# Three PSUM banks for the down products, one for weight preparation, and the base of the result one step earlier

**Profiler page.** How to read it: one execution, slowest core, us unless ns; L and a number is a source line. 1 busy time by engine, 2 the same in 40 slices (tenths; PEclk the granted TensorE clock), 3 DMA queues, 4 the chain that set the end, 5 groups by cost and what they waited for, 6 DMA issues and landing times.

```text
span 1042.7 us, 15026 instructions
## 1 busy us (share of the span) xinstructions
PE 982.4 (94%) x5337; PEld 729.0 (70%) x5337; DVE 683.7 (66%) x1115; ACT 431.1 (41%) x1026; POOL 336.7 (32%) x443
## 2 busy tenths in 40 slices
PE   4899999999999998876999999999999999999997
PEld 2666666666666666654888888888888888888885
DVE  5788786888777896885445545455545455454687
ACT  4388888888888875364111111111110111111010
POOL 1479587696796867752200000000000000000000
PEclk9899999999999999987999999999999999999999
DMA  9102401502103501510530210212102103000242
GB/s 328 72 1 92 132 11 33 202 12 91 52 12 105 200 2 61 202 41 0 122 50 11 41 21 1 41 21 35 27 1 40 21 7 54 2 1 1 81 141 81
DMA packets 109482, 63.84 MB, mean 61 GB/s; under 512 B 89224, under 2 KB 90060, under 8 KB 107872
## 3 DMA queue, kind: packets, MB, share of 16 engines
q1 hardware_dynamic: 106592, 56.56, 19.5%
q10 hardware_dynamic: 2688, 6.29, 1.6%
q0 software_dynamic: 128, 0.03, 0.0%
HBM read 47.11 MB, written 15.75 MB: 60 GB/s over the span
## 4 chain that ended last, share of the span: by engine, by line
PE 51%; DVE 1%; issue 0%; DVEq 0%
PE bank L1675 34%; PE bank L1693 17%; PE bank L1162 1%; DVE gab L1791 0%; DVE arena L1795 0%; DVE arena L1777 0%; DVE act_f L1747 0%; DVE arena L1780 0%; DVE pair_x_hi L1753 0%; DVEq L1794 0%; DVE pair_x_lo L1755 0%; DVEq L1735 0%; DVEq L1745 0%
## 5 line engine op out<-in xcount | busy, mean ns | idle before, releaser
L1722 ACT ACTIVATE act_f<-bank,ffn_scale 128x512 f32<-128x512 f32 x64 | 44.1, 689 | 407.1 <-PE bank L1675 407.1
L931 DVE TENSOR_REDUCE neg_max<-bank 128x1 f32<-128x512 f32 x256 | 158.8, 682 | 52.2 <-PE bank L508 52.0
L690 ACT ACTIVATE probs<-bank,neg_max 128x512 f32<-128x512 f32 x256 | 174.7, 698 | 15.7 <-DVE neg_max L931 15.0
L1747 DVE SCALAR_TENSOR_TENSOR act_f<-bank,ffn_scale,act_f 128x512 f32<-128x512 f32 x64 | 48.0, 750 | 184.1 <-PE bank L1675 184.1
L671 ACT ACTIVATE probs_t<-bank 128x128 f32<-128x128 f32 (+3 forms) x256 | 106.4, 445 | 45.2 <-PE bank L532 44.9
L532 PEld LDWEIGHTS bank<-ident,probs 128*128 128x128 f32 x640 | 74.6, 141 | 69.3 <-issue 54.2
L532 PE MATMUL bank<-ident,probs 128*128 128x128 f32 x640 | 106.5, 281 | 4.2 <-ACT ht_f L641 2.4
L1766 DVE TENSOR_TENSOR arena<-bank,arena 128x512 f32<-128x512 f32 x112 | 77.3, 690 | 48.9 <-PE bank L1693 45.8
L1089 POOL TENSOR_SCALAR_AFFINE_SELECT probs_t<-probs_t 128x128 f32<-128x128 f32 x256 | 82.7, 333 | 80.1 <-ACT probs_t L671 78.4
L1693 PE MATMUL bank<-wdn_hi,pair_x_hi 128*128 128x512 f32 x256 | 104.3, 407 | 2.2 <-DVE gab L1791 2.2
L1675 PE MATMUL bank<-h_hi,wug_hi 128*128 128x512 f32 x256 | 100.4, 392 | 1.8 <-DVEq L1735 1.8
(11 more groups left out here) (229 smaller groups left out, 1797.2 us busy)
## 6 DMA issues: line engine op xcount, KB each, us to landing
tile_a<-in_L_attn_x SPq DMA_DIRECT2D x4, 1024.0 KB, 6.6
wdn<-in_L_ffn_W_down SPq DMA_DIRECT2D x4, 1024.0 KB, 4.9
tile_b<-in_L_wmod SPq DMA_DIRECT2D x4, 1024.0 KB, 5.9
wd_d<-wdn SPq DMA_DIRECT2D x4, 1024.0 KB, 9.1
raw_ug<-in_L_ffn_W_up SPq DMA_DIRECT2D x28, 128.0 KB, 3.0
raw_ug<-in_L_ffn_W_gate SPq DMA_DIRECT2D x28, 128.0 KB, 3.1
raw_dn<-wd_d SPq DMA_DIRECT2D x56, 64.0 KB, 2.2
attn_d<-attn_out SPq DMA_DIRECT2D x12, 256.0 KB, 2.0
```

The lines of the kernel that those rows point to most:

```text
L690: nc.scalar.activation(probs[:, u % HG, :], s_bank[u % HG][:], ACT.Exp, bias=neg_max[:, m % 2, u:u + 1], accum_out=row_sum[:, m % 2, u:u + ...
L931: nc.vector.tensor_reduce(neg_max[:, m % 2, u:u + 1], s_bank[h][:], AX.X, ALU.max, negate=True).then_inc(s["neg_max_done"], 1)
L1722: nc.scalar.activation(act_f[:, ib % 2, :], g_bank[ib % 2][:], ACT.Silu, scale=fs[:, 1, e * EB + ib:e * EB + ib + 1]).then_inc(s["silu_don ...
L1747: nc.vector.scalar_tensor_tensor(out=f, in0=u_bank[ib % 2][:], scalar=fs[:, 0, e * EB + ib:e * EB + ib + 1], in1=f, op0=ALU.mult, op1=ALU. ...
```

**Old kernel.**

| what | value |
|---|---|
| time, median of 3 runs | 1040.82 us (1039.79 to 1044.98) |
| the profiled execution's own time | 1044.42 us |
| its span in the profile | 1042.7 us |
| TensorE matmul busy | 982.4 us (94%) |
| TensorE weight load busy | 729.0 us (70%) |
| VectorE busy | 683.7 us (66%) |
| ScalarE busy | 431.1 us (41%) |
| 511 to 970 us: TensorE, VectorE busy | 459.00, 232.08 us, granted clock 1.00 |
| 1020 to 1042.7 us: TensorE, VectorE busy | 16.61, 17.68 us, granted clock 0.90 |

**Computes.**

```python
# B=4, T=512, H=512, INTER=2048
x = x + ga * attn(layernorm(x) * (1 + ca) + sa)           # called x1 below
h = layernorm(x) * (1 + cb) + sb
h = fwht(h * SU_ug) / SCALE
up   = h @ W_up.T   * (Wscale_ug[:INTER] * SCALE)
gate = h @ W_gate.T * (Wscale_ug[INTER:] * SCALE)
y = fwht((silu(gate) * up) * SU_dp) / SCALE @ W_down.T * (Wscale_dp * SCALE)
x = x + gb * y
```

**Change tried.**

`y_bank` gets three PSUM banks and the transposes and products of weight preparation one. The bank of a down tile is its running number modulo three, and the count that `acc_done` starts from rises from 2 to 3. `base` for step `j` of the last slice is issued in step `j - 1`: that of step 0 in the last step of the slice before, and none in the last step.

```diff
-        g_bank, u_bank, y_bank, prep_bank = bank[0:2], bank[2:4], bank[4:6], bank[6:8]
+        g_bank, u_bank, y_bank, prep_bank = bank[0:2], bank[2:4], bank[4:7], bank[7]
+        YB = len(y_bank)
...
-                return prep_bank[(j // 2) % 2][:]
+                return prep_bank[:]
...
-                            ins = nc.tensor.matmul(y_bank[tt % 2][:], x[:, half, ib, ts], w[:, ib, :],
+                            ins = nc.tensor.matmul(y_bank[(n_ * NT + tt) % YB][:], x[:, half, ib, ts], w[:, ib, :],
...
-                weight_step(nc, t, wd_t, j, prep_bank[(j // 2) % 2]).then_inc(s["prep_psum"], 1)
+                weight_step(nc, t, wd_t, j, prep_bank).then_inc(s["prep_psum"], 1)
...
-            dve.sem_inc(s["acc_done"], 2)
+            dve.sem_inc(s["acc_done"], YB)
...
-                    nc.vector.tensor_tensor(acc[:, at, :], y_bank[tt % 2][:], acc[:, at, :],
+                    nc.vector.tensor_tensor(acc[:, at, :], y_bank[i % YB][:], acc[:, at, :],
...
-                    dve.wait_ge(s["acc_done"], (LAST - 1) * B * NT + (b + 1) * NT + 2)
+                    dve.wait_ge(s["acc_done"], (LAST - 1) * B * NT + (b + 1) * NT + YB)
...
-                    nc.vector.tensor_tensor(last_y[:, tt % 2, :], y_bank[tt % 2][:], out_gate[:, b % 2, :],
+                    nc.vector.tensor_tensor(last_y[:, tt % 2, :], y_bank[i % YB][:], out_gate[:, b % 2, :],
                                             ALU.mult).then_inc(s["acc_done"], 1)
-                    dve.wait_ge(s["acc_done"], i + 3)
+                    dve.wait_ge(s["acc_done"], i + YB + 1)
...
-                if e == LAST:
-                    b, ib = divmod(j, EB)
+                if (e, j) >= (LAST - 1, BE - 1) and (e, j) != (LAST, BE - 1):
+                    b, ib = divmod((j + 1) % BE, EB)
                     for tt in range(ib * NT // EB, (ib + 1) * NT // EB):
                         base(b, tt)
```

**Forecast.** TensorE was taken to bound the feed-forward stage, with VectorE setting the end once the base is gone. Savings of 8.4 us in down products and 4.1 at the end, 12.5 in all, took 1040.8 to 1028.3; expected 1028.5, within 1025 to 1033.

**Effect.** Change in run time: -1.1%.

The change makes the kernel 1.1% faster: 1031.26 us (1027.39 to 1032.95, 6 runs) against 1041.02 us (1038.69 to 1044.98, 6 runs), a ratio of 0.9892 with a 95% interval from 0.9862 to 0.9922. By the ratio that is 11.2 us, between 8.1 and 14.4.

A forecast was written before the change was run, and what follows sets the result against it.

The forecast's parts named there:

- TensorE bounds the feed-forward stage, and any stall of it goes to the end.: Feed-forward stage: TensorE issues matmuls back to back, so any stall goes straight to the end; no size of its own.
- Each down product loses 0.28 us, because the bank of its third tile waits for VectorE, which comes to the first tile only after the activations.: Third token tile of the 30 down products before the last two: removing the wait saves 0.28 us each, 8.4 us.
- A third bank does not move the stall to the fourth tile.: Down products: the fourth tile waits 1.36 us later, harmlessly; if the stall moved and gate delayed VectorE, about 1040 us.
- The earlier base saves 4.1 us at the end.: Kernel's end: without base between the two last finishes, VectorE ends at about 1036.1 instead of 1040.2, saving 4.1 us.
- The single bank for preparation costs nothing.: Weight preparation: one bank costs nothing, since each preparation product already waits for all earlier steps to be split.
- The next gate lands barely in time.: Last slice: the earlier base asks sooner for the next gate, which lands barely in time, but VectorE has slack there.

**Why the prediction was right.**

The main cause is the third bank: it takes away a wait that costs about 0.3 us in each of 30 down products, 8.9 us in all. With the third bank and without the earlier base the kernel took 1031.6 us, 10.0 less than the kernel before, which was measured again beside it at 1041.1; with the earlier base alone it took 1038.0 us. The change itself took 1031.26 us against 1041.02; 1028.5 was forecast, within 1025 to 1033.

- *TensorE bounds the feed-forward stage, and any stall of it goes to the end.* Right. The 30 products became 8.95 us shorter, and the way from the stage's first gate matmul to the last but one product 8.92 us, from 528.35 to 519.43.
- *Each down product loses 0.28 us, because the bank of its third tile waits for VectorE, which comes to the first tile only after the activations.* Right, and the size slightly too small: 5.74 us became 5.44 on the average, 0.30 each, 8.9 us instead of 8.4. With three banks but the old wait for the tile two before, the products were back at 5.72 to 5.76 us, so it is the wait and not the address. With two banks and VectorE adding before the activations, the 28 products that were so reordered took 5.44 us, so the lateness of VectorE is what makes two banks too few.
- *A third bank does not move the stall to the fourth tile.* Right in the body of the stage: in a product that began at 744.27 us the first bank is read by 747.1, and the fourth tile starts at 748.36. In the last product, with the third bank and the base in its old place, it did move there, and was 1.15 us.
- *The earlier base saves 4.1 us at the end.* The mechanism was right: VectorE's two last finishes follow each other without a gap and set the end, and the stall of 2.2 us is gone. The size holds for one execution only. From the start of the last but one down product to the end of the span it took 19.33 us in the profile of the kernel before, in which TensorE's granted clock had fallen behind that stall, and 15.54 after the change: 3.8 us. In a kernel with two banks, the base in its old place and the same stall, but no fall of the clock, that stretch took 17.92 us. So the base is worth 2.4 us, and 1.4 more are won only in executions in which the clock would have fallen; how many do was not measured. The run times do not settle it: the change took 1031.26 us and the third bank alone 1031.6. VectorE's part is the base's four operations, 2.66 us; about 0.3 us of it are lost again, since the span ends 2.7 us after VectorE's last operation instead of 2.4.
- *The single bank for preparation costs nothing.* Right: TensorE has no wait in the stage after the change but the 1.8 us at its first gate product, which was there before, and the stage's body became shorter by what the down products did, 8.92 against 8.95 us.
- *The next gate lands barely in time.* A little worse: VectorE waited 0.7 and 0.3 us for it. It had the slack that was forecast.

The forecast of 12.5 us lies inside the measured 8.1 to 14.4. The profiled executions differ by 13.1, of which 12.7 lie in this stage and at its end. The scatter of single runs, some 6 us, does not seem to be made in the stage's body: from its first gate matmul to the last but one down product it took 519.43 us in both profiles with the third bank and the new wait, 519.99 in the one in which two of the 30 products wait, and 527.93 to 528.35 us in the three in which every one waits, while the moment at which the stage began went from 489.70 to 494.98 us in the six profiles.

**What to carry to other kernels.**

Where an engine is busy without a break and its operations overlap in the profile, look for stalls in the distance from start to start, and in the idle time of its weight loads: a wait that costs 0.3 us and repeats 30 times was invisible in the busy share of the matmuls. The Trainium skill, on its page "Perfetto Trace Analysis", section "Optimization Strategy", says that a gap that repeats on the engine that should be saturated can mean too little SBUF or PSUM for the next tile. Here that is true, though the gap showed in the weight loads and not in the matmuls: with a third bank the products took 5.44 us instead of 5.74. But with two banks and VectorE adding before its other work they took 5.44 us too, and that costs no PSUM.

How many banks are enough can be estimated from this kernel's times. A bank is free when its reader has come and has read it, 2.1 + 0.7 = 2.8 us after the tile was begun; it is wanted again after as many tiles as there are banks, at 1.36 us each, so after 2.7 us with two banks and 4.1 with three. With two it comes about 0.1 us late, with three in time. Where VectorE added first, it came after 1.6 us and had read after 2.3, in time for two.

**What the runs showed of the hardware.**

- The granted clock need not fall after the same stall: behind a stall of 2.16 us it fell to a mean of 0.63 for the next 4.6 us in one execution, which is part of the time at the lower of the two levels, 1.2 GHz, with matmuls 0.43 us apart instead of 0.23; behind one of 2.21 us in another kernel's execution, and of 1.15 us in a third, it stayed at 1.00, 2.4 GHz. Why it fell in the one and not in the others no run shows.
- Here a wait cost TensorE more than its own length: in the kernel before, the first matmul behind it came 0.37 us after the one before it, and the next 0.34 us later, both instead of 0.23, so that a first matmul that began 0.14 us late went with 0.30 us more for the whole product.
